# Own batch's scores from rounded parts in three products, with a second convolution and one scaling moved

**Profiler page.** One profiled execution on the slowest core, in us unless ns is written; L12 is line 12 of the kernel. 1 busy time (PEld: TensorE's weight loads), 2 busy tenths in 40 slices (PEclk: granted clock), 3 DMA queues, 4 the chain that ended last, 5 costly groups with the idle time before them and its releaser, 6 DMA issues.

```text
span 158.9 us, 3762 instructions; the slowest of 8 cores (157.0 to 158.9 us)
## 1 busy us (share of the span) xinstructions
PE 149.2 (94%) x1268; PEld 113.0 (71%) x1268; DVE 124.1 (78%) x412; ACT 117.4 (74%) x358; POOL 75.2 (47%) x84
## 2 busy tenths in 40 slices
PE   7778989999999989999999899999999999999993
PEld 3336965766665776879888688888777877777871
DVE  0137898799999869665437799998999887999880
ACT  3237986768678887953389999888888878887770
POOL 4005920046001212107000049999699985988960
PEclk9999999999999999999999999999999999999999
DMA  6899999999999999999980000000000000000000
GB/s 121 201 296 324 222 301 320 342 344 344 311 210 215 217 212 215 217 215 215 212 167 0 0 4 2 0 2 6 0 0 0 0 16 0 2 4 2 0 16 15
DMA packets 4312, 21.02 MB, mean 132 GB/s; under 512 B 466, under 2 KB 1605, under 8 KB 2117
## 3 DMA queue, kind: packets, MB, share of 16 engines
q0 software_dynamic: 2304, 16.78, 43.1%
q1 hardware_dynamic: 1845, 3.94, 8.8%
q10 hardware_dynamic: 144, 0.07, 0.2%
HBM read 20.59 MB, written 0.19 MB: 131 GB/s over the span
## 4 chain that ended last, share of the span: by engine, by line
PE 59%; POOL 10%; ACT 9%; DVE 8%; DMA 5%; issue 4%; POOLq 1%; SPq 1%; ACTq 0%; DVEq 0%
POOL acc L1112 10%; PE bank L681 9%; PE bank L683 9%; PE bank L682 9%; PE bank L445 6%; DMA win<-win_in 5%; PE bank L390 5%; PE bank L363 2%; PE bank L627 2%; PE bank L307 2%; PE bank L381 2%; PE bank L454 1%; ACT v_lo L838 1%; PE bank L497 1%; PE bank L508 1%
## 5 line engine op out<-in xcount | busy, mean ns | idle before, releaser
L1112 POOL TENSOR_TENSOR acc<-acc,zring 126x512 f32<-126x512 f32 x41 | 53.9, 1330 | 24.3 <-ACT zring L1011 21.9
L1011 ACT ACTIVATE zring<-bank,fa 126x128 f32<-126x128 f32 x168 | 47.5, 394 | 8.6 <-PE bank L683 8.4
L1479 DVE SCALAR_TENSOR_TENSOR acc<-bank,fa,acc 126x128 f32<-126x128 f32 x182 | 49.2, 341 | 2.9 <-PE bank L683 2.7
L681 PE MATMUL bank<-v_hi,xhi 128*126 128x512 f32 x95 | 38.1, 401 | 0.5 <-DVE acc L1476 0.5
L683 PE MATMUL bank<-v_hi,xlo 128*126 128x512 f32 x95 | 37.7, 396 | 0.0
L682 PE MATMUL bank<-v_lo,xhi 128*126 128x512 f32 x95 | 37.5, 394 | 0.0
L681 PEld LDWEIGHTS bank<-v_hi,xhi 128*126 128x126 f32 x95 | 17.7, 187 | 5.0 <-issue 0.9
L683 PEld LDWEIGHTS bank<-v_hi,xlo 128*126 128x126 f32 x95 | 17.7, 186 | 4.3
L682 PEld LDWEIGHTS bank<-v_lo,xhi 128*126 128x126 f32 x95 | 17.8, 187 | 4.2
L1073 POOL DMA_DIRECT2D v_lo<-vw x8 | 7.1, 1008 | 21.8 <-ACT v_lo L838 21.8
L838 ACT ACTIVATE v_lo<-v_hi 128x512 fp32r<-128x512 f32 x22 | 12.8, 629 | 0.1
(11 more groups left out here) (227 smaller groups left out, 269.9 us busy)
## 6 DMA issues: line engine op xcount, KB each, us to landing
v_hi<-vw POOLq DMA_DIRECT2D x8, 1024.0 KB, 17.6
v_lo<-vw POOLq DMA_DIRECT2D x8, 1024.0 KB, 17.0
pack_c<-pack_c_in SPq DMA_DIRECT2D x1, 1152.0 KB, 11.4
win<-win_in SPq DMA_DIRECT2D x3, 371.0 KB, 8.5
wqkt<-wqkt_in SPq DMA_DIRECT2D x1, 512.0 KB, 9.7
win<-win_in SPq DMA_DIRECT2D x2, 185.5 KB, 2.9
rows<-rows_in SPq DMA_DIRECT2D x1, 192.0 KB, 10.9
pack_b<-pack_b_in SPq DMA_DIRECT2D x1, 190.5 KB, 9.7
```

Of the source, the lines that this page charges most:

```text
L681: pe.matmul(to[R, :], xhi[:, i, :], v_hi[:, cols(c, GRP), :], start=True, stop=False)
L1011: ins = act.activation(to, product_bank(i, c)[R, cols(j)], ACT.Copy, scale=fa[R, i, GRP * c + j:GRP * c + j + 1])
L1112: pool.tensor_tensor(to, to, zring[R, n % ZR, :], ALU.add).then_inc(s["accp"], 1)
L1479: dve.scalar_tensor_tensor(to, prod, w, to, ALU.mult, ALU.add).then_inc(s["acc_step"], 1)
```

**Old kernel.**

| | before |
|---|---|
| median of 2 runs | 168.64 us (160.73 and 176.55) |
| profiled execution, its time | 160.66 us |
| profiled execution, its span on the slowest core | 158.9 us |
| spans of all 8 cores | 157.0 to 158.9 us |
| mean granted TensorE clock, each core | 0.997 to 1.000 |
| busy: TensorE, VectorE, ScalarE, GpSimd | 149.2, 124.1, 117.4, 75.2 us |

**Computes.**

```python
h = tok(x)                         # 8 batches, 371 tokens, 128 channels, batch-normalised over all
x1 = layernorm(layernorm(h))       # g, b of the attention on the inner one
q, k, v = split(x1_padded @ w_qkv) # q / 8; 384 tokens, 8 heads of 64
q_l, k_l = q.mean_of_6, k.mean_of_6        # 64 landmarks
attn1 = softmax(q @ k_l.T)         # own batch: query scores
attn2 = softmax(q_l @ k_l.T)       # all batches, for the inverse's first scale
attn3 = softmax(q_l @ k.T)         # own batch: key scores
z = attn2.T / (max(col) * max(row))        # maxima over all batches
for _ in range(6):
    xz = attn2 @ z
    z = 0.25 * z @ (13 * I - xz @ (15 * I - xz @ (7 * I - xz)))
out = (attn1 @ z @ (attn3 @ v) + conv33(v)) @ w_out + b_out
h = h + layernorm(h) + out         # residuals
u = layernorm(h)                   # dist: of u to the 128 positions
h = h + einsum('btn,btd,nde->bte', softmax(scales / (dist + 0.1)), u, value_weight) @ out_W.T + out_b
```

**Change tried.** The token matrix `y`, `a_own` and `b_own` are each split by GpSimd into a rounded high part and the remainder, in a one-pass format (float32r). A score product becomes three: high by high, high by low and low by high, summed in one bank. The unsplit `a_own` is no longer copied. On TensorE the convolution of the second pair moves from behind the key scores to ahead of the first square, into another bank, and the first key scores move behind that square. ScalarE evacuates the first square ahead of the first exponentials of the key scores, and the second convolution ahead of its negations. The first new S stays without its factor of -factor/4; that factor is put into the evacuation of its square, and into three constants that VectorE uses once.

```diff
@@ -446,12 +456,16 @@
                 mm.then_inc(s[signal], 1)
 
             def keys_scores(p, k):
-                pe.matmul(bank[k][:, 0:NK], b_own[:, 2 * p:2 * p + 2, :], y[:], start=True, stop=True)\
-                    .then_inc(s["sim3_mm"], 1)
+                hi, lo = b_hi[:, 2 * p:2 * p + 2, :], b_lo[:, 2 * p:2 * p + 2, :]
+                pe.matmul(bank[k][:, 0:NK], hi, y_hi[:], start=True, stop=False)
+                pe.matmul(bank[k][:, 0:NK], hi, y_lo[:], start=False, stop=False)
+                pe.matmul(bank[k][:, 0:NK], lo, y_hi[:], start=False, stop=True).then_inc(s["sim3_mm"], 1)
 
             def query_scores(i, k):
-                pe.wait_ge(s["a_kept"], 1)
-                pe.matmul(bank[k][R, :], y[:, tile(i)], a_own[:], start=True, stop=True).then_inc(s["sim1_mm"], 1)
+                pe.wait_ge(s["ab_parts"], 4)
+                pe.matmul(bank[k][R, :], y_hi[:, tile(i)], a_hi[:], start=True, stop=False)
+                pe.matmul(bank[k][R, :], y_hi[:, tile(i)], a_lo[:], start=False, stop=False)
+                pe.matmul(bank[k][R, :], y_lo[:, tile(i)], a_hi[:], start=False, stop=True).then_inc(s["sim1_mm"], 1)
 
 
             pe.wait_ge(s["x_done"], 1)
...
@@ -471,11 +485,13 @@
 
             column_sums(0)
             column_sums(1)
-            pe.wait_ge(s["b_evac"], 1)
-            keys_scores(0, 5)
+            convolve(1, 7)
             pe.wait_ge(s["x1_evac"], 1)
             pe.wait_ge(s["sub2"], 2)
             heads_product(bank[0][:, 0:PM], pS[0], lambda r, p: pS[0][r, p, :], "s2_mm")
+            pe.wait_ge(s["b_evac"], 1)
+            pe.wait_ge(s["ab_parts"], 6)
+            keys_scores(0, 5)
             column_sums(2)
             column_sums(3)
             keys_scores(1, 6)
@@ -487,9 +503,9 @@
             for k in range(2):
                 mm = pe.transpose(bank[1][:, k * P:(k + 1) * P], cm[:, k:k + 1].to_broadcast([P, P]), ident)
             mm.then_inc(s["cmb_mm"], 1)
+            pe.wait_ge(s["conv_evac"], 2)
             keys_scores(2, 7)
             keys_scores(3, 4)
-            convolve(1, 3)
 
             def project(i, pairs=range(PAIRS)):
 
...
@@ -600,7 +616,6 @@
                     a1_transposed(1, 1)
 
             fill(0, 0)
-            pe.wait_ge(s["conv_evac"], 2)
             query_scores(0, 3)
             for k in range(1, ITERS):
                 iteration(k)
...
@@ -862,6 +877,7 @@
             exponentials2(3)
             act.wait_ge(s["xx_mm"], 1)
             act.activation(pS[0][:], by_block(bank[2][:, 0:PM]), ACT.Copy).then_inc(s["x1_evac"], 1)
+            convolved(1, 7)
             negated(14, 16)
 
             def exponentials3(p):
@@ -885,17 +901,20 @@
 
             def squared(k):
                 act.wait_ge(s["s2_mm"], k + 1)
-                act.activation(pS2[:], by_block(bank[0][:, 0:PM]), ACT.Copy).then_inc(s["s2_evac"], 1)
-
+                if k == 1:
+
+                    act.wait_ge(s["c_step"], 6)
+                act.activation(pS2[:], by_block(bank[0][:, 0:PM]), ACT.Copy, scale=cmx[:, 7:8] if k == 1 else 1.0)\
+                    .then_inc(s["s2_evac"], 1)
+
+            squared(0)
             exponentials3(0)
-            squared(0)
             negated(16, 17)
             exponentials3(1)
             negated(17, 18)
             act.wait_ge(s["x3_mm"], 1)
             act.activation(pZ[:], by_block(bank[2][:, 0:PM]), ACT.Copy, scale=-7.0).then_inc(s["scaled"], 1)
             negated(18, 20)
-            convolved(1, 3)
             convolved(2, 5)
 
             act.wait_ge(s["poly_step"], 2)
...
@@ -1078,15 +1100,30 @@
                 high_load(k)
 
             pool.wait_ge(s["eyes_set"], 1)
+            pool.wait_ge(s["y_evac"], 1)
+            pool.wait_ge(s["pads"], 4)
+            pool.tensor_copy(y_hi[:], y[:]).then_inc(s["ab_parts"], 1)
+            pool.wait_ge(s["ab_parts"], 1)
+            pool.tensor_tensor(y_lo[:], y[:], y_hi[:].bitcast(F32), ALU.subtract).then_inc(s["ab_parts"], 1)
+            pool.wait_ge(s["ab_parts"], 2)
             pool.wait_ge(s["a_evac_a"], 2)
             pool.wait_ge(s["a_evac_v"], 2)
-            pool.tensor_copy(a_own[:], big_a[:, 0].rearrange("p h m -> p (h m)")).then_inc(s["a_kept"], 1)
-            pool.wait_ge(s["a_kept"], 1)
+            own = big_a[:, 0].rearrange("p h m -> p (h m)")
+            pool.tensor_copy(a_hi[:], own).then_inc(s["ab_parts"], 1)
+            pool.wait_ge(s["ab_parts"], 3)
+            pool.tensor_tensor(a_lo[:], own, a_hi[:].bitcast(F32), ALU.subtract).then_inc(s["ab_parts"], 1)
+            pool.wait_ge(s["ab_parts"], 4)
             pool.wait_ge(s["ld_rows"], 16)
             pool.wait_ge(s["h_sum"], 1)
             pool.tensor_tensor(h[R], h[R], b_out[R, None, :].to_broadcast([TILE, TILES, P]), ALU.add)\
                 .then_inc(s["h_plus"], 1)
-            for k in range(VLOADS - 1):
+            for k in range(3):
+                low_added(k)
+            pool.wait_ge(s["b_evac"], 1)
+            pool.tensor_copy(b_hi[:], b_own[:]).then_inc(s["ab_parts"], 1)
+            pool.wait_ge(s["ab_parts"], 5)
+            pool.tensor_tensor(b_lo[:], b_own[:], b_hi[:].bitcast(F32), ALU.subtract).then_inc(s["ab_parts"], 1)
+            for k in range(3, VLOADS - 1):
                 low_added(k)
             for i in range(TILES):
                 pool.wait_ge(s["e1_sum"], 2 * i + 2)
...
@@ -1291,12 +1328,13 @@
             dve.wait_ge(s["scaled"], 5)
             S1 = pS[1]
             dve.scalar_tensor_tensor(S1[:], by_block(bank[0][:, 0:PM]), factor, pZ[:], ALU.mult, ALU.add).then_inc(s["poly_step"], 1)
-            for k, lower in enumerate(pY):
-                dve.wait_ge(s["poly_step"], k + 1)
-                dve.scalar_tensor_tensor(S1[:], S1[:], factor, lower[:], ALU.mult, ALU.add).then_inc(s["poly_step"], 1)
-            dve.wait_ge(s["poly_step"], 3)
-            dve.tensor_scalar(S1[:], S1[:], factor, -1 / 4, ALU.mult, ALU.mult).then_inc(s["s_done"], 1)
-            dve.tensor_scalar(quarter, factor, -1 / 4, None, ALU.mult).then_inc(s["c_step"], 1)
+            dve.wait_ge(s["poly_step"], 1)
+            dve.scalar_tensor_tensor(S1[:], S1[:], factor, pY[0][:], ALU.mult, ALU.add).then_inc(s["poly_step"], 1)
+            dve.scalar_tensor_tensor(cmx[:, 7:8], factor, 1 / 16, factor, ALU.mult, ALU.mult).then_inc(s["c_step"], 1)
+            dve.wait_ge(s["consts"], 2)
+            dve.tensor_tensor(cmx[:, 4:7], quarters[:], factor.to_broadcast([P, 3]), ALU.mult).then_inc(s["c_step"], 1)
+            dve.wait_ge(s["poly_step"], 2)
+            dve.scalar_tensor_tensor(S1[:], S1[:], factor, pY[1][:], ALU.mult, ALU.add).then_inc(s["s_done"], 1)
 
             def eye(k):
                 return eyes[:, k, None, :].to_broadcast([P, PAIRS, M])
...
@@ -1336,7 +1374,8 @@
                     dve.wait_ge(s["s_done"], k)
                 else:
                     dve.wait_ge(s["s_done"], k)
-                dve.scalar_tensor_tensor(pSq[:], S[:], 7 / 4, eye(0), ALU.mult, ALU.add).then_inc(s["sq_done"], 1)
+                dve.scalar_tensor_tensor(pSq[:], S[:], cmx[:, 5:6] if k == 1 else 7 / 4, eye(0), ALU.mult, ALU.add)\
+                    .then_inc(s["sq_done"], 1)
                 dve.wait_ge(s["sq_done"], k)
                 dve.wait_ge(s["s2_evac"], k + 1)
                 dve.scalar_tensor_tensor(pD[:], pS2[:], -1 / 4, pSq[:], ALU.mult, ALU.add)\
...
@@ -1355,12 +1394,16 @@
                 if k < ITERS - 1 and k != RESYNC - 1:
                     n = k + 1 if k < RESYNC else k
                     dve.wait_ge(s["sn_mm"], n - 1)
-                    dve.scalar_tensor_tensor(pS[(k + 1) % 2][:], S[:], 13 / 4, by_block(bank[1][:, 0:PM]), ALU.mult, ALU.add)\
+                    dve.scalar_tensor_tensor(pS[(k + 1) % 2][:], S[:], cmx[:, 6:7] if k == 1 else 13 / 4, by_block(bank[1][:, 0:PM]), ALU.mult, ALU.add)\
                         .then_inc(s["s_done"], 1)
                 dve.wait_ge(s["pn_mm"], k)
 
                 dve.wait_ge(s["y_mm"], k)
-                dve.tensor_tensor(pP[:], by_block(bank[2][:, 0:PM]), eye(1), ALU.add).then_inc(s["p_done"], 1)
+                if k == 1:
+                    dve.scalar_tensor_tensor(pP[:], by_block(bank[2][:, 0:PM]), quarter, eye(1), ALU.mult, ALU.add)\
+                        .then_inc(s["p_done"], 1)
+                else:
+                    dve.tensor_tensor(pP[:], by_block(bank[2][:, 0:PM]), eye(1), ALU.add).then_inc(s["p_done"], 1)
                 if k == 1:
                     maxima3(3)
```

More of the change, by code:

```diff
@@ L118, in audio_tower @@
         cm = sb("cm", [P, 2])
-        cmx = sb("cmx", [P, 5])
+        cmx = sb("cmx", [P, 8])
+        quarters = sb("quarters", [P, 3])
         y = sb("y", [P, NK])
@@ L136, in audio_tower @@
         rest = sb("rest", [P, PAIRS, TP], at=early)
+        halves = ExitStack()
+        b_own = sb("b_own", [P, HEADS, M], at=halves)
+        b_hi = sb("b_hi", [P, HEADS, M], F32R, at=halves)
+        b_lo = sb("b_lo", [P, HEADS, M], F32R, at=halves)
```

(22 more changed lines are left out.)

**After the run.** The edit hardly moved the run time (+0.48%).

The changed kernel is slower by 0.48 per cent: the ratio of its time to that of the kernel before is 1.0048, with a 95% interval of 1.0036 to 1.006, or about 0.8 us (0.0048 x 160). The medians are 161.11 us (43 runs) and 160.56 us (42 runs). The medians contain runs in which one die ran at a lower clock; the ratio leaves them out and is the number to go by.

The account below looks back on a forecast made before the run. VectorE, then TensorE, was taken to set the pace between 44 and 63 us. The stretch to 59 us comes about 0.1 us later or unchanged: 160.7 + 0.1 - 0.7 = 160.1 us, range 159.2 to 161.3 us.

Parts of the forecast that it names:

- The change acts between 44 and 63 us: First inverse iterations: VectorE sets the pace from about 44 to 55 us, then TensorE's chain of waits from 59 us.
- The split of the keys makes VectorE slip by 0.3 us: Near 47 us: low part ready near 46.8, first key product ends near 47.5, VectorE's maximum slips about 0.3 us.
- GpSimd and VectorE disturb each other while the keys are split: Strongest way to a loss: low part 1.5 us later, VectorE's row behind the first maximum moves along, 161.5 us.
- Unscaled S gives 0.2 us back: First S on VectorE, about 51 us: drops a pass of about 0.35 us, adds one of about 0.15 us.
- Two query products give 0.35 us each: TensorE's chain: two query products of 1.05 to 1.12 us become about 0.7 us each, 0.7 us off together.

**Why the prediction was wrong.**

How late a stage comes is counted here from each core's aggregation of the batch norm, as the median of the eight cores.

**The main cause.** GpSimd's split of `y` at 22 to 24 us runs beside VectorE's squares of the centred tokens and holds them; they are on the way to the landmarks and to everything behind. On all eight cores the last square ends 1.1 us later. Put alone into the kernel before, with nothing that reads its results, this split made the kernel 0.76 per cent slower (1.2 us); moved to 42 us, all else as changed, it took the changed kernel from 0.48 per cent above the kernel before to 0.21 per cent below. With all the splits cut to two columns the kernel was 0.71 per cent faster than before (1.1 us).

**"The change acts between 44 and 63 us": the step that failed.** The forecast was a gain of 0.6 us; the kernel lost 0.8 us. The forecast looked only where the products are. It costed the split of the keys, and it put the splits of `y` and `a_own`, which run at 22 and 34 us, at nothing without a reason. But VectorE is on the path at that time, and the splits hold it. The split of `y` cost 1.11 us and that of `a_own` 0.55 us, by the stages of the two profiles. With the split of `y` moved away, the transpose of the own scores still started 0.57 us late; with all splits cut it started on time. The split of `a_own` lies beside four negations of the value weights, which took 3.73 us instead of 2.65; about half of that delay was swallowed before the transpose.

**"The split of the keys makes VectorE slip by 0.3 us": size and reason were off.** The first maximum of the key scores came 0.64 us later still than the splits ahead of it explain. With the key split cut it gained only 0.13 us; with all splits cut 0.51 us remained. What holds it is mostly the order: the key scores now wait behind the square, and the square waits for its operand. With all splits cut the three short products took 0.79 us, where the one product before took 0.91, and VectorE idled 0.54 us for the last of them. The square ahead of them gained nothing: it started 31.74 us after the aggregation instead of 31.65.

**"GpSimd and VectorE disturb each other while the keys are split", the forecast's way to a loss:** the kind of disturbance was right, its place was not. Beside the split of the keys VectorE reduces, and its reductions took 0.68 and 0.69 us, as before; GpSimd's subtraction took 1.27 us where the forecast counted 1.04, and not 1.5 us more. Which pass runs on VectorE decides: squares with both operands in SBUF (0.28 us) were held to 0.59 and 1.08 us, negations from SBUF to SBUF were held, while reductions, subtractions from a bank and reciprocals were not. The Trainium skill, "SBUF — State Buffer", section "Who interferes with whom", says that a VectorE instruction with two SBUF inputs contends with a GpSimd instruction that reads SBUF, that `tensor_scalar` can enter modes that take both port pairs, and that `tensor_reduce` on this chip never contends; the second to issue waits out the other's whole instruction. The trace agrees: the 1.08 us square began 0.20 us after the 1.14 us subtraction (23.27 and 23.07) and ended 0.14 us after it (24.35 and 24.21).

**"Unscaled S gives 0.2 us back": right in direction, too small.** From the first maximum to the last pass of the first P the kernel took 6.44 us instead of 6.91, also with all splits cut: 0.47 us. Nearly all of it is the dropped pass: from the first step of S to the first pass of P VectorE took 1.46 us (52.77 to 54.23) instead of 1.90 (51.25 to 53.15), without a wait in either row. The forecast took the dropped pass at 0.35 us and charged 0.15 us for the one that was added; but two small passes now lie between two steps of S, which start only 0.54 us apart instead of 0.52.

**"Two query products give 0.35 us each": half of it.** One took 1.12 us on the chain before and the other 1.05; now they take 0.96 and 0.88, so 0.16 and 0.17 us each came off. Only the second and third product of a group take 0.23 us on the chain; the first takes 0.50 and 0.42 us, and the forecast had counted it at 0.23. The first of these two groups also starts 0.15 us sooner, which the rounded products do not explain: in the kernel before, the chain ran to it through ScalarE's negations of the value weights (1.04 us), and now it does not. The whole step is worth 0.47 us.

**A gain that was not forecast.** The stretch from the values' product to that of Y with the weighted values takes 8.36 us instead of 8.83. In the kernel before, TensorE stops inside the fifth step's product of Y; see the last section. Nothing in the change aims at that stop, so this part of the gain is luck.

The sum: +1.11 + 0.55 + 0.64 - 0.47 - 0.47 - 0.47 = +0.89 us at the end of the inverse, beside the 0.8 us measured at the end of the kernel.

**What to carry to other kernels.**

Work that is given to an idle GpSimd is not free for that alone. Here it cost nothing beside VectorE's reductions, its reciprocals and a pass that reads a bank, and it cost time beside squares with both operands in SBUF and negations from SBUF to SBUF that were on the path. Look at what VectorE runs at that very time, for every place where the change adds such work, also far ahead of where its results are used. Here moving the same two instructions by 20 us, beside reductions and passes that read a bank, was worth 1.1 us. A short group of products on TensorE is not priced by the rate of a long run: three products, counted at 0.23 us each, took 0.88 and 0.96 us.

**What the runs showed of the hardware that was not expected.**

In the kernel before, TensorE stops for some tenths of a microsecond in the middle of the fifth step's product of Y, with nothing that the profile shows to wait for. The timeline of the kernel before at 74 to 76 us:

```profile
74.29 1.07 PE L445 MATMUL bank<-pY,pP 64*64 64x64 f32 x16
...
75.03 0.19 PEld L445 LDWEIGHTS bank<-pY,pP 64*64 64x64 f32 x2 [0.26 <-issue]
```

and the same product in the changed kernel:

```profile
74.90 0.63 PE L455 MATMUL bank<-pY,pP 64*64 64x64 f32 x16
```

The stretch around it took 8.83 us before and 8.90 us with the split of `y` added, but 8.35 to 8.38 us in the changed kernel and the three others made from it (medians of eight cores). Before, the product took 0.78 to 1.3 us on all eight cores; in the changed kernel it took 0.63 us on seven and 0.88 us on one, and with the key split cut up to 1.18 us on three. Core by core, the stretch is longer by what the product is longer. So the stop goes mostly with the program and not with the splits; 0.47 us of the change's gain, as much as all of the query products gave, is this stop. What causes it is open: no run was made for it.
